# Transposes moved from TensorE to the DMA engines in a pre-norm transformer layer on eight cores

## The chip, the cores and the metric

One Trainium2 chip, eight cores, the same program on each with its own part of the tokens. The metric is the device time of the slowest core in microseconds, as a median over runs. TensorE (PE) multiplies and, here, transposes; VectorE (DVE), ScalarE (ACT) and GpSimd (POOL) work beside it; SyncE (SP), ACT and POOL issue DMAs on queues of their own.

## What is computed

The reference, cut to its core:

```python
x = x + attn(layernorm(x))      # 8 KV heads of 128; 32 query heads in groups of 4
x = x + ffn(layernorm(x))
# attn: q, k, v = x @ wq, x @ wk, x @ wv
#       the queries of a group meet the same k and v; softmax(q k / sqrt(128)) v; @ wo
# ffn:  x @ kernel + bias + B_eff (A_eff x) + B_shared (A_shared x)
#       A_eff, B_eff = gate-weighted sums over 16 LoRAs of rank 32
```

x is 4 x 2048 x 4096 in float32; two cores share a batch row, 1024 tokens each ("own"), and each computes K and V of its neighbour's 1024 tokens ("oth") itself. The kernel computes eight heads of query, where head h takes the sum of wq's four matrices that its group names.

## The kernel before

**Tiles.** 128 tokens x 4096 make a tile. Tiles 0 to 7 are oth, 8 to 15 own, 16 to 23 the own tiles again after attention. A tile is loaded in float32 (xb, 2 MB, two buffers), VectorE takes its statistics (bn1), ScalarE writes it normalised in bfloat16 to xtm (norm1, one buffer), TensorE transposes it in 32 blocks into psS (ln_t), and VectorE and ScalarE copy two quarters each into xc[t // 4] (evac_lt1). xc[3] lies over xc[0], so tiles 12 to 15 can't be written before the last group that reads xc[0], group 29.

**Projections.** A group is 32 matmuls of 512 columns into one of two PSUM banks psP. Groups 0 to 31 are K and V of the oth tokens, in two halves c. A weight slice (1 MB in bfloat16, cast while POOL loads it) goes into a ring of four, later five. T_AFTER names the groups behind which tiles 4 to 11 are transposed; 12 to 15 stand around groups 30 and 31. ScalarE evacuates a K group into koth, a V group into vf; TensorE transposes V in blocks of 128 x 128 (vt_oth, vt_own) and ScalarE copies it into voth and vown.

**Own heads.** 64 steps g, eight per head. A step has three quarter projections of head h; with a lag of five steps the scores, the maximum (DVE), the exponential (ACT), the scaling, 16 transposes of P (pt_half) and, every second step, PV. head_groups gives the order of a head's six groups, FIRST_HEAD for head 0. Wq's slice is the sum of four loads: POOL issues each with accumulation in two halves, each waiting for the one before. Ring slot 4 of head 1's wq is the memory of xtm. From step 8 VectorE sums LoRA's A and B from lraw (32 loads on SP) into lacc and lout; both go out to DRAM (s_tmpa, s_tmpb) and come back as A_cat and B_cat with the shared halves after Wo.

**Wo.** 64 groups of 8 matmuls, eight per tile. VectorE adds each to the x tile (xr) and takes statistics (bn2); SP stores the tile (store_xnew) and loads the one after next into the same buffer (load_xr); ScalarE normalises into x2tm (norm2, one buffer), TensorE transposes after the steps of LN2T_AFTER, ScalarE copies into xn2.

**FFN.** 64 results of 32 matmuls and one LoRA matmul. The first four tiles run before Ax (64 matmuls against A_cat), since they need neither A_cat nor tiles 20 to 23. POOL loads kernel slices (kerb, nine buffers); ACT loads x back (res); SP stores.

Order is written by hand; each engine runs its own program and waits on semaphores. SP's queue before: x tiles, LoRA's loads, then the xr loads and stores, A_cat and B_cat, bias, the outputs.

## Time and profile before

| | us |
|---|---|
| median of 3 runs | 1477.19 (1473.5 to 1477.3) |
| the profiled execution | 1481.19 |
| its span, slowest core (core 6) | 1479.6 |
| spans of the eight cores | 1466.4 to 1479.6 |
| PE / DVE / ACT busy | 1382.7 / 606.0 / 369.5 |

The span runs from the first to the last instruction. In the rows, "PE L645" is TensorE at line 645, "psP<-xc,ring" its output and inputs; PEld is the weight load, SPq a DMA-issuing instruction of SP. A matmul's duration includes its way through the array, so several overlap; times between starts tell the rate. DMA share is the mean busy share of 16 DMA engines and can pass 1 where packets overlap.

### The profile page before, as it was taken

How to read it: one execution, taken by the hardware profiler on the slowest of the kernel's cores; microseconds unless marked ns; L12 is line 12 of the kernel's file. 1: busy time of each engine (PE TensorE's matmuls, PEld its weight loads, DVE VectorE, ACT ScalarE, POOL GpSimd, SP SyncE). 2: the span in 40 equal slices, each digit the busy share in tenths (PEclk: the TensorE clock that was granted, in tenths of full speed). 3: DMA queues.
4: the chain of work that ended last, by engine and by line, in shares of the span. 5: the costliest groups of instructions: out<-in, count | busy, mean ns of one | idle time of the engine just before them, and what ended most of it. 6: DMA issues, size and time to landing. Idle time of an engine off the chain costs nothing.

```text
span 1479.6 us, 20625 instructions; the slowest of 8 cores (1466.4 to 1479.6 us)
## 1 busy us (share of the span) xinstructions
PE 1382.7 (93%) x7936; PEld 701.2 (47%) x7936; DVE 606.0 (41%) x866; ACT 369.5 (25%) x385; POOL 93.3 (6%) x142
## 2 busy tenths in 40 slices
PE   1198999988999999999999999997999999999999
PEld 1144554444455555555555555553444444444443
DVE  3553241020566767765555696730311111111111
ACT  3352341142333333333333346450000000000000
POOL 0000000011110111101110000010000000000000
PEclk9599999998999999999999999998999999999999
DMA  8867674479998998979974547799977376485410
GB/s 212 213 201 182 145 193 113 80 146 152 143 177 157 180 165 160 179 135 144 144 118 70 143 171 232 295 193 219 191 193 159 106 177 135 122 186 117 117 57 36
DMA packets 56366, 231.54 MB, mean 156 GB/s; under 512 B 13840, under 2 KB 13840, under 8 KB 42768
## 3 DMA queue, kind: packets, MB, share of 16 engines
q0 software_dynamic: 23744, 109.59, 47.5%
q1 hardware_dynamic: 23312, 103.86, 20.4%
q10 hardware_dynamic: 9216, 16.78, 4.1%
q8 instruction: 67, 1.10, 0.3%
q14 instruction: 27, 0.22, 0.1%
HBM read 305.70 MB, written 34.08 MB: 230 GB/s over the span
## 4 chain that ended last, share of the span: by engine, by line
PE 84%; DMA 8%; DVE 4%; ACT 2%; issue 1%; DVEq 0%; SPq 0%; ACTq 0%; POOLq 0%
PE psP L645 35%; PE psS L814 15%; PE psP L814 7%; PE psP L787 5%; PE psT L730 4%; PE psS L717 4%; DMA xb<-x_oth 3%; PE psO L742 3%; PE psO L814 3%; PE psT L814 3%; DMA A_cat<-last 3%; DVE stats L486 2%; PE psS L639 2%; ACT xtm L304 2%; PE psS L837 1%
## 5 line engine op out<-in xcount | busy, mean ns | idle before, releaser
L645 PE MATMUL psP<-xc,ring 128*128 128x512 bf16 x2560 | 588.9, 381 | 17.8 <-DVE xc L495 17.8
L645 PEld LDWEIGHTS psP<-xc,ring 128*128 128x128 bf16 x2560 | 245.6, 98 | 290.1 <-issue 23.2
L814 PE MATMUL psS<-kerb,xn2c 128*128 128x512 bf16 x1024 | 226.6, 379 | 0.0
L516 DVE TENSOR_REDUCE asm<-psS 128x1 f32<-128x2048 f32 x64 | 146.5, 2289 | 102.8 <-PE psS L717 102.7
L386 ACT ACTIVATE P<-psS,asm 128x2048 bf16<-128x2048 f32 x64 | 125.9, 1967 | 170.3 <-DVE asm L516 148.9
L814 PEld LDWEIGHTS psS<-kerb,xn2c 128*128 128x128 bf16 x1024 | 97.6, 98 | 120.8 <-issue 7.5
L522 DVE COPY PT<-psT 128x1024 bf16<-128x1024 bf16 x128 | 88.3, 690 | 87.6 <-PE psT L730 87.5
L787 PE MATMUL psP<-wos,O_fm 128*128 128x512 bf16 x512 | 114.4, 379 | 0.3 <-DVE xr L566 0.3
L814 PE MATMUL psP<-kerb,xn2c 128*128 128x512 bf16 x512 | 113.6, 379 | 0.0
L486 DVE BATCH_NORM_STATS2 stats<-xb 128x6 f32<-128x512 f32 x128 | 77.5, 679 | 67.8 <-DMA xb<-x_oth 48.7
L622 DVE TENSOR_TENSOR res<-res,psS 128x512 f32<-128x512 f32 x32 | 22.0, 688 | 182.6 <-PE psS L820 182.6
L639 PE MATMUL psS<-idn,xtm 128*128 128x128 bf16 x512 | 40.8, 252 | 58.7 <-ACT xtm L304 58.3
L730 PEld LDWEIGHTS psT<-idn,P 128*128 128x128 bf16 x1024 | 67.2, 98 | 32.4 <-issue 5.8
L730 PE MATMUL psT<-idn,P 128*128 128x128 bf16 x1024 | 78.0, 219 | 3.1 <-DVE PT L522 3.1
L814 PEld LDWEIGHTS psP<-kerb,xn2c 128*128 128x128 bf16 x512 | 48.9, 98 | 59.8 <-issue 3.2
L787 PEld LDWEIGHTS psP<-wos,O_fm 128*128 128x128 bf16 x512 | 49.3, 98 | 56.7 <-issue 1.2
L614 DVE TENSOR_TENSOR res<-res,bias_sb 128x512 f32<-128x512 f32 x64 | 43.7, 684 | 64.7 <-DMA bias_sb<-bias_b 59.6
L639 PEld LDWEIGHTS psS<-idn,xtm 128*128 128x128 bf16 x512 | 38.2, 116 | 62.3 <-issue 61.1
L304 ACT ACTIVATE xtm<-xb,stats 128x4096 bf16<-128x4096 f32 x16 | 60.8, 3800 | 18.3 <-DVE stats L479 12.9
L880 POOL DMA_DIRECT2D ring<-wq x48 | 42.7, 896 | 253.8 <-DMA ring<-wq 248.6
L814 PE MATMUL psO<-kerb,xn2c 128*128 128x512 bf16 x256 | 57.1, 379 | 0.0
L814 PE MATMUL psT<-kerb,xn2c 128*128 128x512 bf16 x256 | 57.1, 379 | 0.0
(80 smaller groups left out, 872.6 us busy)
## 6 DMA issues: line engine op xcount, KB each, us to landing
ring<-wq POOLq DMA_DIRECT2D x64, 512.0 KB, 9.1
kerb<-ker POOLq DMA_DIRECT2D x32, 1024.0 KB, 20.1
xb<-x_oth SPq DMA_DIRECT2D x8, 2048.0 KB, 11.7
ring<-wk POOLq DMA_DIRECT2D x16, 1024.0 KB, 11.2
ring<-wv POOLq DMA_DIRECT2D x16, 1024.0 KB, 12.4
xb<-x_own SPq DMA_DIRECT2D x8, 2048.0 KB, 9.3
xr<-x_own SPq DMA_DIRECT2D x8, 2048.0 KB, 10.1
s_xnew<-xr SPq DMA_DIRECT2D x8, 2048.0 KB, 9.5
```

What stands on the lines that cost most here:

```text
L304: e.activation(dst, src, AF.Identity, scale=st(t, 4), bias=st(t, 5)).then_inc(a_norm, 1)
L386: e.activation(P[n % 2][:, :], psS[:, :], AF.Exp, bias=nmx[n % 2], accum_out=sexp[n % 2]).then_inc(a_exp, 1)
L486: op = e.bn_stats(st(t, 16 + 6 * k, 6), xb[t % 2][:, k * 512:(k + 1) * 512])
L516: e.tensor_reduce(nmx[n % 2], psS[:, :], AX.X, ALU.max, negate=True).then_inc(v_max, 1)
L522: e.tensor_copy(PT3[:, half * 8:(half + 1) * 8, (m % 2) * 128:(m % 2 + 1) * 128], psT3).then_inc(v_pt, 1)
L639: op = e.transpose(psL[:, g * 1024 + k * 128:g * 1024 + (k + 1) * 128], src[:, kc * 128:(kc + 1) * 128], idn[:, :])
L645: op = e.matmul(psP[gid % 2], w[:, kc * 128:(kc + 1) * 128], x[:, kc * CH:(kc + 1) * CH], start=(kc == 0), stop=(kc == NKC - 1))
L717: op = e.matmul(psS[:, c * 512:(c + 1) * 512], q, kk[:, (c % 2) * CH:(c % 2 + 1) * CH], start=True, stop=True)
L730: op = e.transpose(psTb[:, k * 128:(k + 1) * 128], P[m % 2][:, blk * 128:(blk + 1) * 128], idn[:, :])
L742: op = e.matmul(psO[:, 0:256], v[:, (blk % 8) * 128:(blk % 8 + 1) * 128], PT3[:, blk, :], start=(blk == 0), stop=(blk == 15))
L787: op = e.matmul(psP[w % 2], O_fm[:, hh * TOWN + qt * 128:hh * TOWN + (qt + 1) * 128], wos[cb][:, hh * 512:(hh + 1) * 512], start=(hh == 0) ...
L814: op = e.matmul(cbank[t], xt[:, kc * CH + (t % 4) * 128:kc * CH + (t % 4 + 1) * 128], kerb[j % 9][:, k * 512:(k + 1) * 512], start=(kc == ...
```

## The change

1. Tiles 8 to 23 are transposed by DMA from xtm or x2tm straight into their place (ln_dma on SP, semaphore d_lt), instead of by TensorE and copied out. ScalarE's norm of tile t waits for the DMA transpose of t - 1. Tiles 0 to 7 stay on TensorE, with a new place for tiles 4 to 7 (T_AFTER).
2. All V groups are transposed by DMA from vf (vt_oth and vt_own on SP, d_vt); PV and the next use of vf wait for it.
3. Four x buffers for tiles 0 to 7 and the first four tiles issued at once; tiles 4 to 9 follow when the first weight slice is in. The first weight slice waits for x tile 3, where it waited for tile 1.
4. VectorE copies a tile out before the next tile's statistics from tile 4 on. NORM_AFTER names the groups behind which ScalarE normalises.
5. Head 0 runs K0, V0, Q0, K1, V1, Q1; its second half waits for tile 15's transpose, as do the wq loads of head 1.
6. A_cat has its own memory: VectorE writes LoRA's A into it in step 23 and the shared half, loaded as a 33rd lraw load, in step 40. The trip to DRAM and the two late loads are gone.

```diff
-FIRST_HEAD = [("K", 0), ("V", 0), ("K", 1), ("Q", 0), ("V", 1), ("Q", 1)]
+FIRST_HEAD = [("K", 0), ("V", 0), ("Q", 0), ("K", 1), ("V", 1), ("Q", 1)]
...
-T_AFTER = {0: 4, 1: 5, 2: 6, 3: 7, 9: 8, 11: 9, 13: 10, 15: 11}
-
-LN2T_AFTER = {4: 0, 5: 1, 7: 2, 9: 3, 11: 4, 13: 5, 15: 6}
+T_AFTER = {1: (4,), 2: (5,), 3: (6, 7)}
+
+NORM_AFTER = {0: 4, 6: 9, 8: 10, 10: 11, 12: 12, 29: 13, 30: 14}
...
+    A_cat = sb("A_cat", [128, 2 * 1024], BF16, 203.5)
+
+    xb = [sb(f"xb{i}", [128, D], F32, off) for i, off in enumerate((96, 112, 64, 80))]
...
-            for t in range(16):
+            def load_x(t):
                 src = x_oth if t < 8 else x_own
-                if t >= 2:
-                    e.wait_ge(a_norm, t - 1)
-                e.dma_start(out=xb[t % 2][:, :], in_=src[(t % 8) * 128:(t % 8 + 1) * 128, :]).then_inc(d_x[t % 2], 16)
+                if 4 <= t < 8:
+                    e.wait_ge(a_norm, t - 3)
+                elif t >= 8:
+                    e.wait_ge(a_norm, t - 3 if t < 10 else t - 1)
+                e.dma_start(out=xb[x_buf(t)][:, :], in_=src[(t % 8) * 128:(t % 8 + 1) * 128, :]).then_inc(d_x[x_buf(t)], 16)
+
+            def ln_dma(t):
+                e.wait_ge(a_norm, t + 1)
+                e.dma_start_transpose(out=ln_dst(t), in_=(xtm if t < 16 else x2tm)[:, :]).then_inc(d_lt, 16)
+
+            for t in range(4):
+                load_x(t)
+            e.wait_ge(d_ring[0], 16)
+            def vt_oth(gi):
+                sl, c = OTH[gi]
+                k = V_OTH.index(gi)
+                e.wait_ge(a_grp, gi + 1)
+                e.dma_start_transpose(out=Voth[sl // 2][:, c * CH:(c + 1) * CH].rearrange("p (j d) -> p j d", d=128),
+                                      in_=vf[k % 2][:, :]).then_inc(d_vt[k % 2], 16)
+
+            def vt_own(h, c):
+                e.wait_ge(a_grp, own_group(h, "V", c) + 1)
+                if h >= 2:
+                    e.wait_ge(t_o, 4 * (h - 1))
+                e.dma_start_transpose(out=Vown[h % 2][:, c * CH:(c + 1) * CH].rearrange("p (j d) -> p j d", d=128),
+                                      in_=vf[c][:, :]).then_inc(d_vt[c], 16)
+
+            for t in range(4, 10):
+                load_x(t)
+            vt_oth(1)
+            vt_oth(3)
+            for t, gi in ((8, 5), (9, 7)):
+                ln_dma(t)
+                load_x(t + 2)
+                vt_oth(gi)
+            ln_dma(10)
+            load_x(12)
+            vt_oth(10)
+            ln_dma(11)
+            load_x(13)
+            vt_oth(11)
+            load_x(14)
+            for gi in V_OTH[6:14]:
+                vt_oth(gi)
+            e.wait_ge(t_grp, 30)
+            ln_dma(12)
+            load_x(15)
+            vt_oth(29)
+            ln_dma(13)
+            ln_dma(14)
+            vt_oth(31)
+            ln_dma(15)
 
             e.wait_ge(t_grp, 32)
-            for k in range(32):
+            vt_own(0, 0)
+            vt_own(0, 1)
+            for k in range(33):
+                if k >= 1 and k % 8 == 0:
+                    vt_own(k // 8, 0)
+                    vt_own(k // 8, 1)
...
+                src = lat[k] if k < 16 else lbt[k - 16] if k < 32 else last
+                e.dma_start(out=lraw[k % 2][:, :], in_=src).then_inc(d_lraw[k % 2], 16)
+            for h in range(5, 8):
+                vt_own(h, 0)
+                vt_own(h, 1)
+                if h == 5:
+                    e.wait_ge(v_lout, 2)
+                    e.dma_start(out=s_tmpb.rearrange("r (a c) -> (r a) c", a=4),
+                                in_=lout[:, :]).then_inc(d_tmp, 16)
...
             load_xr(1)
             for qt in (0, 1):
                 store_xnew(qt)
-                e.wait_ge(a_norm, 17 + qt)
+                ln_dma(16 + qt)
                 e.wait_ge(d_xnew[qt], 16)
                 load_xr(qt + 2)
             e.wait_ge(t_pt, 128)
             e.wait_ge(t_o, 32)
             load_xr(4)
             load_xr(5)
-            store_xnew(2)
-            store_xnew(3)
+            for qt in (2, 3):
+                store_xnew(qt)
+                ln_dma(16 + qt)
+            e.wait_ge(d_xnew[2], 16)
+            e.wait_ge(d_xnew[3], 16)
             for qt in (4, 5):
                 store_xnew(qt)
-                e.wait_ge(a_norm, 17 + qt)
+                ln_dma(16 + qt)
                 e.wait_ge(d_xnew[qt], 16)
                 load_xr(qt + 2)
             store_xnew(6)
-            e.wait_ge(a_norm, 23)
+            ln_dma(22)
             e.wait_ge(d_xnew[6], 16)
-            e.wait_ge(d_tmp[0], 16)
-            e.dma_start(out=A3[:, :, 0:32], in_=s_tmpa.rearrange("p (kc r) -> p kc r", r=32)).then_inc(d_acat[0], 16)
-            e.wait_ge(d_tmp[1], 16)
+            e.wait_ge(d_tmp, 16)
             e.dma_start(out=B_cat[0:32, :], in_=s_tmpb).then_inc(d_bcat[0], 16)
             store_xnew(7)
-            e.wait_ge(a_norm, 24)
+            ln_dma(23)
             e.wait_ge(d_xnew[7], 16)
             e.dma_start(out=bias_sb[:, :], in_=bias_b).then_inc(d_bias, 16)
...
+                if 1 <= t <= 8:
                     e.wait_ge(t_lt, 4 * t)
+                elif t > 8:
+                    e.wait_ge(d_lt, lt_dma(t - 1))
                 e.activation(dst, src, AF.Identity, scale=st(t, 4), bias=st(t, 5)).then_inc(a_norm, 1)
 
             def norm1(t):
...
-                        e.wait_ge(t_vt, k - 1)
+                        e.wait_ge(d_vt[k % 2], 16 * (k // 2))
...
+            for gi in range(32):
+                if gi in (2, 3):
+                    norm1(gi + 3)
                 evac_oth(gi)
-                if gi >= 1 and gi - 1 in V_OTH:
-                    evac_vt_oth(gi - 1)
                 if gi in T_AFTER:
-                    evac_lt1(T_AFTER[gi])
-                    norm1(T_AFTER[gi] + 1)
-                if gi == 29:
-                    norm1(13)
-                    evac_lt1(12)
-                    norm1(14)
-                    evac_lt1(13)
-            norm1(15)
-            evac_lt1(14)
-            evac_lt1(15)
-            evac_oth(31)
+                    evac_lt1(T_AFTER[gi][0])
+                if gi in NORM_AFTER:
+                    norm1(NORM_AFTER[gi])
+                if gi == 3:
+                    norm1(7)
+                    evac_lt1(7)
+                    norm1(8)
...
+                if g == 1:
+                    norm1(15)
...
-                    e.wait_ge(t_lt, 4 * (16 + qt))
+                    e.wait_ge(d_lt, lt_dma(15 + qt))
...
-            for t in range(1, 13):
+            for t in (1, 2, 3):
                 bn1(t)
                 evac_lt1(t - 1)
                 ln_scale(t)
-            bn1(13)
-            bn1(14)
-            ln_scale(13)
-            evac_lt1(12)
-            ln_scale(14)
-            evac_lt1(13)
-            bn1(15)
-            evac_lt1(14)
-            ln_scale(15)
-            evac_lt1(15)
+            for t in range(4, 16):
+                if t <= 8:
+                    evac_lt1(t - 1)
+                bn1(t)
+                ln_scale(t)
...
-                    e.tensor_copy(lout[:, :], lacc[:, :]).then_inc(v_lout, 1)
+                    if k == 15:
+                        e.tensor_copy(A3[:, :, 0:32], lacc.rearrange("p (kc r) -> p kc r", r=32)).then_inc(v_lout, 1)
+                    else:
+                        e.tensor_copy(lout[:, :], lacc[:, :]).then_inc(v_lout, 1)
...
+                if g == 40:
+                    e.wait_ge(d_lraw[0], 16 * 17)
+                    e.tensor_copy(A3[:, :, 32:64], lraw[0].rearrange("p (kc r) -> p kc r", r=32)).then_inc(v_lout, 1)
...
+            for gi in range(32):
                 proj_oth(gi, range(32))
-                if gi >= 1 and gi - 1 in V_OTH:
-                    vt_oth(gi - 1)
-                if gi in T_AFTER:
-                    ln_t(T_AFTER[gi], xtm)
-            ln_t(12, xtm)
-            proj_oth(30, range(16))
-            ln_t(13, xtm)
-            proj_oth(30, range(16, 32))
-            vt_oth(29)
-            ln_t(14, xtm)
-            proj_oth(31, range(16))
-            ln_t(15, xtm)
-            proj_oth(31, range(16, 32))
+                for t in T_AFTER.get(gi, ()):
+                    ln_t(t)
...
-                        e.wait_ge(v_lt, 24 + 8 * c)
-                        e.wait_ge(a_lt, 24 + 8 * c)
+                        e.wait_ge(d_lt, lt_dma(11 + 4 * c))
...
-                e.wait_ge(a_vt, 16 + heads_done)
+                e.wait_ge(d_vt[0], 144 + 16 * h)
+                e.wait_ge(d_vt[1], 144 + 16 * h)
...
-            e.wait_ge(a_lt, 48)
+            e.wait_ge(d_lt, lt_dma(19))
...
-            e.wait_ge(d_acat[0], 16)
-            e.wait_ge(d_acat[1], 16)
-            e.wait_ge(a_lt, 64)
+            e.wait_ge(v_lout, 3)
+            e.wait_ge(a_exp, 64)
+            e.wait_ge(d_lt, lt_dma(23))
...
-                    e.wait_ge(t_lt, 64)
+                    e.wait_ge(d_lt, lt_dma(15))
...
-                    e.wait_ge(d_x[1], 16)
-                if n == 1:
-                    e.wait_ge(d_x[1], 32)
+                    e.wait_ge(d_x[3], 16)
```

## Rows read from the trace of the kernel before

**Rows 1.** The page, part 4: the chain that ended last, by engine.
```profile
PE 84%; DMA 8%; DVE 4%; ACT 2%; issue 1%; DVEq 0%; SPq 0%; ACTq 0%; POOLq 0%
```

**Rows 2.** Busy time by stage: us, engines' busy us (instructions), TensorE clock, DMA share, GB/s.
```profile
0.00:75.09 75.09, 13.95 (x128) 13.11 (x129) 33.17 (x68) 24.79 (x18) 2.45 (x8) 0.71 0.86 214
75.09:119.29 44.20, 38.58 (x260) 21.78 (x261) 27.90 (x57) 26.30 (x21) 0.00 (x0) 0.92 0.59 197
119.29:310.60 191.31, 191.31 (x1013) 91.89 (x1013) 38.70 (x76) 48.38 (x55) 9.70 (x17) 0.99 0.62 137
310.60:346.50 35.90, 26.13 (x210) 16.38 (x209) 11.47 (x24) 21.36 (x18) 4.59 (x6) 0.86 0.88 156
346.50:835.00 488.50, 485.39 (x3206) 271.59 (x3204) 298.24 (x327) 168.22 (x204) 57.42 (x77) 1.00 0.88 153
835.00:977.04 142.04, 138.66 (x884) 73.90 (x885) 111.69 (x182) 67.85 (x57) 5.62 (x9) 1.00 0.61 208
977.04:1036.45 59.41, 48.77 (x261) 24.03 (x260) 2.39 (x7) 12.61 (x12) 1.39 (x3) 0.89 1.09 197
1036.45:1479.60 443.15, 439.96 (x1981) 188.48 (x1980) 82.48 (x128) 0.00 (x0) 12.14 (x23) 1.00 0.56 133
```

**Rows 3.** DMA queue q1, page, then window 973 to 1020: packets, MB, share.
```profile
q1 hardware_dynamic: 23312, 103.86, 20.4%
...
q1 hardware_dynamic: 4304, 2.62, 29.4%
```

**Rows 4.** DMA issues: instruction, count, size, median us from issue to landing.
```profile
ring<-wk POOLq DMA_DIRECT2D x16, 1024.0 KB, 11.2
...
out<-res SPq DMA_DIRECT2D x64, 256.0 KB, 2.8
...
A_cat<-s_tmpa SPq DMA_DIRECT2D x1, 256.0 KB, 35.7
```

**Rows 5.** Timeline, 0 to 110 us: start, us, instruction, idle before and releaser.
```profile
12.91 4.84 DVE L486 BATCH_NORM_STATS2 stats<-xb 128x6 f32<-128x512 f32 x8 [12.91 <-DMA xb<-x_oth]
...
19.47 0.67 POOL L862 DMA_DIRECT2D ring<-wk  x1 [18.77 <-DMA xb<-x_oth]
...
27.55 0.21 DVE L479 TENSOR_SCALAR stats<-stats 128x1 f32<-128x1 f32 x1
...
37.07 4.84 DVE L486 BATCH_NORM_STATS2 stats<-xb 128x6 f32<-128x512 f32 x8 [9.30 <-DMA xb<-x_oth]
...
56.62 3.57 PE L639 MATMUL psS<-idn,xtm 128*128 128x128 bf16 x32 [4.15 <-ACT xtm L304]
...
68.02 4.85 DVE L486 BATCH_NORM_STATS2 stats<-xb 128x6 f32<-128x512 f32 x8 [16.07 <-DMA xb<-x_oth]
...
75.09 8.79 PE L645 MATMUL psP<-xc,ring 128*128 128x512 bf16 x32 [14.90 <-DVE xc L495]
```

**Rows 6.** Timeline, Wo stage, tiles 5 and 6.
```profile
945.84 1.95 PE L639 MATMUL psS<-idn,x2tm 128*128 128x128 bf16 x32
...
947.63 13.98 PE L787 MATMUL psP<-wos,O_fm 128*128 128x512 bf16 x64
...
949.70 0.69 DVE L566 TENSOR_TENSOR xr<-xr,psP 128x512 f32<-128x512 f32 x1 [1.29 <-DMA xr<-x_own]
...
951.14 3.80 ACT L420 ACTIVATE x2tm<-xr,stats 128x4096 bf16<-128x4096 f32 x1 [0.73 <-DVE stats L479]
```

**Rows 7.** Timeline of POOL, heads 0 to 2.
```profile
323.02 0.55 POOL L862 DMA_DIRECT2D ring<-wv  x1 [14.92 <-PE psP L645]
...
351.11 0.53 POOL L878 DMA_DIRECT2D ring<-wq  x1 [3.87 <-DMA ring<-wq]
...
383.69 0.86 POOL L880 DMA_DIRECT2D ring<-wq  x1 [2.83 <-PE psP L645]
...
456.29 0.55 POOL L862 DMA_DIRECT2D ring<-wk  x1 [20.51 <-PE psP L645]
```

**Rows 8.** Timeline of TensorE, Ax.
```profile
1019.05 16.47 PE L837 MATMUL psS<-xn2c,A_cat 128*64 128x512 bf16 x64 [10.64 <-DMA A_cat<-last]
```

More of the change, by code:

```diff
@@ L160, in build_nc, with x_buf, x_loads @@
     A3 = A_cat.rearrange("p (kc r) -> p kc r", r=64)
+    def x_buf(t):
+        return t % 4 if t < 8 else t % 2
+    def x_loads(t):
+        return t // 4 + 1 if t < 8 else (t - 8) // 2 + 3
     def st(t, i, n=1):
@@ L183, in build_nc @@
         d_gate = sem("d_gate")
-        d_x = [sem("d_x0"), sem("d_x1")]
+        d_x = [sem(f"d_x{i}") for i in range(4)]
+        d_lt = sem("d_lt")
+        d_vt = [sem("d_vt0"), sem("d_vt1")]
         d_ring = [sem(f"d_ring{i}") for i in range(5)]
@@ L200, in build_nc @@
         t_grp = sem("t_grp")
-        t_vt = sem("t_vt")
         t_s = sem("t_s")
@@ L744, in pv @@
                 op.then_inc(t_o, 1)
-            def vt_own(h):
-                e.wait_ge(a_grp, own_group(h, "V", 1) + 1)
-                if h == 0:
-                    e.wait_ge(a_vt, 16)
-                else:
-                    e.wait_ge(a_o, 4 * h)
-                for k in range(8):
-                    op = e.transpose(psOb[:, k * 128:(k + 1) * 128], vf[k // 4][:, (k % 4) * 128:(k % 4 + 1) * 128],
-                                     idn[:, :])
-                op.then_inc(t_vt, 1)
             for g in range(64):
```

106 lines of the change are left out of this document (19 added, 87 removed).

## The prediction, made before the changed kernel ran

> **What bounds the kernel now.** The chain that ended last is read first: TensorE holds 84% of it, DMA 8% [rows 1]. TensorE work taken away is thus time taken away, except where something else ends the wait. The stages follow [rows 2]: 75.1 us up to the first projection, 44.2 for the first four groups, 191.3 for groups 4 to 29, 35.9 for tiles 12 to 15 and groups 30 and 31, 488.5 for the own heads, 142.0 for Wo, 59.4 for the first four FFN tiles and Ax, 443.2 for the rest. TensorE is busy throughout from 119 to 310 and nearly so in the heads and in Wo; it idles 61 us in the first stage, 5.6 in the second, 9.8 in the fourth and 10.6 in the seventh. The same rows give the DMA engines' share: 0.86 at the start, 0.88 in the fourth and fifth stages, 1.09 in the seventh. So the work moves from the busiest engine to queues that are full in places, and the issue is how late a DMA transpose ends.
>
> **The price of a DMA transpose.** The trace has none, and no copy from SBUF to SBUF. One tile is 1 MB. From below: queue q1 moved 103.86 MB in 20.4% of 16 engines' 1479.6 us [rows 3], 46.5 engine-us per MB, so a tile as a plain copy keeps all 16 engines for 3.0 us (W). From above: a tile in 128-column blocks is 128 x 32 = 4096 pieces, as many as A_cat's load has. Q1 in the window 973 to 1020 took 29.4% of 752 engine-us = 221 for 2.62 MB and 4304 packets [rows 3]; some 110 are ordinary bytes, 111 the small packets, 27 ns each. That makes W = 6.9 us. I take W = 5, between the two. A 256 KB store lands in 2.8 us [rows 4], of which 0.7 is movement by the first rate: 2 us of latency. Beside other traffic I stretch W by 1.4, so T = 2 + 1.4W: 6 us, 9 us (taken), 12 us. The far end is A_cat's own time to landing, 35.7 us [rows 4].
> The Trainium skill (DMA: Bandwidth & Descriptors, Latency and other measured facts) gives DMA transposes an effective 261 GB/s; by it W would be 4.0 us, and the sum below some 11 us better. The Trainium skill (VectorE: DVE Perf Modes, The three transpose paths) gives 1309 ns for one 128x128 block by DMA against 390 ns on TensorE, which speaks against the change: 32 blocks in turn would be an estimated 42 us per tile. No row shows either.
>
> **Start, -19.** Tile 0 lands at 12.9, tile 1 at 18.8 [rows 5]: one tile per 5.9 us, so four queued at once are in at about 31. Now tile 2 is in only at 37.1 and tile 4, on which VectorE waits before it copies tile 3 out, at 68.0 [rows 5]. With both waits gone, tile 2's statistics start when tile 1's scale is written, at 27.8; from tile 2's statistics (37.07) to the end of tile 3's transposes (56.62 + 3.57) is 23.1 us, and two copies add 1.9. First projection: 27.8 + 25.0 = 53 instead of 75. The first weight slice waits for all four tiles (31) and lands by about 42 (11.2 us [rows 4]), hidden; if x were not in before 42 this would begin to show. Slices 1 to 3 and tiles 4 to 7 then want some 20 + 24 us of the queues while PE has four groups of 7; I give 3 of the 22 us back.
>
> **Groups 4 to 29, -11.** 26 groups of 6.91 us are 179.7, against 191.3. What goes is four tiles' transposes (1.79 us each, 945.84 to 947.63 [rows 6]) and most V transposes (56 ns each). ScalarE's norm of a tile now waits for the transpose before it (one xtm), and evacuations queue behind it. Norms 9 to 12 come every two groups, 13.8 us, and need T + 3.9 = 13 (the norm is 3.80 [rows 6]): just hidden; from T = 10 each costs its excess. I leave 1 us.
>
> **Tiles 12 to 15, -5.** Let A be the end of group 29. Transpose 12 starts there (xc[3] lies on xc[0]); then norm, transpose, three times; x15's load (6 us) sits between the first two in SP's queue, some 4 us. Tile 15 is in at A + 4T + 3 x 3.9 + 4 = A + 52. The groups that don't need it (30, 31, K0, V0, Q0) fill 5 x 6.91 = 34.6, so PE stalls S = 4T - 19 = 17 us. That also covers Q0, which moves from fourth to third: its last load landed 28.1 us after the V slice went out at the end of group 30 (323.0 to 351.1 [rows 7]), and it is now wanted 20.7 after: 7 us late, a floor under S. Without the change this stretch is 35.9, with it 13.8 + 17. Head 1's Q loads now wait for transpose 15, as its ring slot is xtm; the last of them went out 32.6 us after the first of its half (351.11 to 383.69) and a load takes 9.1 [rows 4, 7], 42 us where some 48 are left. V0's evacuation and the scores wait on nothing later.
>
> **Own heads, -3.** 64 V transposes at 56 ns are 3.6 us. A V group's transposes (128 KB each, 3 to 6 us) have 1.6 steps of 7.6 us (488.5 / 64) before PV. SP waits for V groups amid LoRA's loads, which are two slots ahead. The two copies into A_cat lie on VectorE, busy 298 of 488 us [rows 2]. Half a microsecond is left for misses.
>
> **Wo, -3.** Seven tiles' transposes go, 12.5 us. But the load of x tile 6 already came 1.3 us late, behind the store of tile 4 from the same buffer [rows 6]. Tile time falls by 1.8, and the transpose (7 us with contention) goes into SP's queue ahead of that load: 1.3 + 1.8 + 7, less 2 that PSUM's second bank hides, is 8; tile 7 and tiles 2 and 3 another 2. ScalarE's chain T + 3.9 fits in 13.8 here too.
>
> **First FFN tiles and Ax, -13.** Now PE waits 10.6 us for A_cat (35.7 us to land for one half [rows 4]) and Ax then runs in 16.5 us instead of 64 x 0.216 = 13.8 [rows 8]. The floor is 27.6 + 13.8 + 0.9 = 42.3. Tile 23's transpose stands behind transpose 22, the store of tile 7 (6 us) and eight kernel loads on the other queue. SP's share there I put at 45% (A_cat and B_cat, near 14 us of movement, took 36). Tile 5's norm ended 9 us after the tile's last matmul (945.84 to 954.94 [rows 6]); tile 6's thus ends at -5, counted from Wo's end. Transpose 22 (5 / 0.45 = 11 us) is moved by +6, the store (6.1 / 0.45) by +19.5, transpose 23 by +30.5 and landed near +32, against +27.6: 4 us stall. So 46.5 for 59.4.
>
> **Sum.** -19 - 11 - 5 - 3 - 3 - 13 = -54. The profiled execution took 1481.2 us, its slowest core's span 1479.6: 1427. It was 4.0 above the median, 1477.2, from which the sum gives 1423. I predict 1425.
>
> **Rivals.** *Short transposes* (W = 3, T = 6): S = 7 by Q0 (-15), groups 4 to 29 -11.6, Wo -6.5, FFN -17: -73, 1406. For: SBUF to SBUF leaves HBM out. Against: 4096 small pieces.
> *Queues full* (W as forecast, but weights and kernel slices come late too): SP's transposes take POOL's share where it is 0.88 to 1.09; Q0's chain in the first head goes from 7 us late to about 20, one head slips 5, kernel loads 2 and 3 each come 5 late: -54 + 30, 1453. For: POOL waits for ring<-wq at every step (3.87 us there). Against: once per head it waits 20.5 us for a free slot [rows 7].
> *Slower: the single xtm/x2tm buffer becomes the pace.* Norm, transpose, norm for 16 tiles. At T = 16: groups 9 to 12 +5, S = 45 (+23), Wo 7 x (19.9 - 13.8) = 43 on 142 (+31), FFN +9, own -3, start -19: +46 less 6 for what PE drops between, +35 to +40, about 1515. The sum crosses zero near T = 14. At T = 36, the A_cat row, it would be some 1870. For: two stages at full DMA; against: it needs twice W's upper bound. The Trainium skill's 1309 ns per block (VectorE: DVE Perf Modes, The three transpose paths) belongs to this case; the A_cat price has 0.02 of its chance.
> *It doesn't do what it says*: the four x tiles don't land sooner, since eight cores load at once. The start then gives 8 instead of 19: 1436, inside the forecast.
>
> **How the numbers follow.** Forecast (T 7.5 to 10.5, about 8 us of time per us of T: 1410 to 1442) 0.44; short 0.20; full queues 0.18; slower by the buffer 0.14, with most of it between T = 14 and 16; cases that cancel 0.04. The measurement can tell some 0.3%, 4.4 us. Faster 0.82, same 0.04, slower 0.14. The range runs from 1398 (short, with the start at its full 22 and a little more) to 1476 (full queues, to T = 12 to 13), which leaves out most of the slow case and a few per cent below.
>
> **What would show it.** PE's first projection at 53; group 4 near 100; transposes landing in about 9 us, V's in 3 to 6; PE idle some 17 us between Q0 and K1 of head 0, released by tile 15's transpose; Wo at 139 with VectorE waiting for xr at tiles 6 and 7; no wait for A_cat and one of about 4 us for tile 23. It is wrong if T is outside 6 to 12 or if PE stalls on weights that waited behind transposes.

## The result, and the profile after

Before, the median was 1477.24 us; the changed kernel takes 1660.34 us (median of 4 runs, 1644.03 to 1695.65). The ratio is 1.121, with a 95% interval of 1.109 to 1.134; it leaves disturbed executions out and so is not quite the quotient of the medians. The forecast was 1425 us, range 1398 to 1476, with 0.14 on slower. The change went the other way from the forecast. The profiled execution took 1644.0 us, its slowest core's span (core 1) was 1642.5.

First the page of the changed kernel: the chain that ended last, and the two DMA queues. They answer to [rows 1] and [rows 3].

```profile
PE 64%; DMA 23%; ACT 4%; DVE 3%; another core or an unknown queue 3%; issue 2%; SPq 1%; DVEq 0%; ACTq 0%; POOLq 0%
...
q0 software_dynamic: 19632, 109.32, 42.4%
q1 hardware_dynamic: 102656, 124.84, 31.4%
```

TensorE's share fell from 84 to 64%, and DMA's rose from 8 to 23%. Queue q1 carries 102656 packets where it carried 23312.

The stages again, columns as in [rows 2], cut at the same places of the work:

```profile
0.00:53.60 53.60, 14.24 (x129) 13.39 (x130) 27.91 (x56) 24.48 (x17) 2.46 (x8) 0.84 0.85 220
53.60:116.87 63.27, 41.78 (x256) 23.71 (x257) 30.39 (x61) 25.81 (x20) 0.00 (x0) 0.84 0.74 217
116.87:362.10 245.23, 182.05 (x825) 81.49 (x826) 31.63 (x67) 34.04 (x35) 9.69 (x17) 0.87 0.96 128
362.10:375.90 13.80, 13.80 (x65) 6.27 (x64) 5.70 (x12) 4.51 (x4) 2.33 (x3) 1.00 0.97 167
375.90:961.70 585.80, 493.03 (x3157) 271.97 (x3156) 304.20 (x342) 169.03 (x201) 59.06 (x80) 0.92 0.86 139
961.70:1122.29 160.59, 133.02 (x693) 64.05 (x693) 112.71 (x184) 45.61 (x33) 5.28 (x10) 0.94 0.87 252
1122.29:1199.27 76.98, 45.16 (x196) 20.51 (x197) 2.97 (x8) 5.18 (x4) 0.00 (x0) 0.78 0.90 198
1199.27:1642.50 443.23, 439.95 (x1981) 188.45 (x1980) 80.56 (x126) 0.00 (x0) 12.15 (x23) 1.00 0.52 126
```

| stage | before | forecast | after |
|---|---|---|---|
| to the first projection | 75.1 | 53 | 53.6 |
| groups 0 to 3 | 44.2 | 47 | 63.3 |
| groups 4 to 29 | 191.3 | 180.3 | 245.2 |
| groups 30, 31 and the wait for tiles 12 to 15 | 35.9 | 30.8 | 13.8 + 45.7 |
| own heads without that wait | 488.5 | 485.5 | 540.1 |
| Wo | 142.0 | 139 | 160.6 |
| first FFN tiles and Ax | 59.4 | 46.5 | 77.0 |
| rest | 443.2 | 443.2 | 443.2 |

The start came as forecast. All the stages between it and the last one took longer than forecast. In groups 4 to 29 the DMA engines' share rose from 0.62 to 0.96, while the rate fell from 137 to 128 GB/s: the engines are busy nearly all the time, and move less.

Now the timeline of SyncE's queue in the changed kernel, the tile transposes (start, duration of the instruction on SyncE, engine, line, operation). A row marked x2 runs from the start of the first instruction to the end of the second, with the wait between them:

```profile
124.92 34.85 SPq L252 DMA_TRANSPOSE xc<-xtm  x1
188.71 6.16 SPq L252 DMA_TRANSPOSE xc<-xtm  x1
201.12 27.77 SPq L252 DMA_TRANSPOSE xc<-xtm  x1
244.11 5.58 SPq L252 DMA_TRANSPOSE xc<-xtm  x1
...
378.15 56.47 SPq L252 DMA_TRANSPOSE xc<-xtm  x2
440.50 4.88 SPq L252 DMA_TRANSPOSE xc<-xtm  x1
...
1113.41 47.83 SPq L252 DMA_TRANSPOSE xn2c<-x2tm  x1
1167.30 12.36 SPq L252 DMA_TRANSPOSE xn2c<-x2tm  x1
```

Some take 5 or 6 us, the last one 12, and some 28 to 48; of the 56.47 the transpose of tile 13 has 45.49. The price isn't one number. GpSimd's timeline says what lay beside the first of them, tile 8:

```profile
124.48 0.53 POOL L849 DMA_DIRECT2D ring<-wk  x1 [89.20 <-PE psP L674]
131.39 0.53 POOL L849 DMA_DIRECT2D ring<-wv  x1 [6.37 <-PE psP L674]
138.29 0.53 POOL L849 DMA_DIRECT2D ring<-wk  x1 [6.38 <-PE psP L674]
145.20 0.53 POOL L849 DMA_DIRECT2D ring<-wv  x1 [6.38 <-PE psP L674]
```

Four weight slices of 1 MB, one 0.4 us before the transpose and three behind it. ScalarE's timeline then shows when the buffer xtm came free (norms of tiles 9, 11 and 14), and TensorE's who waited for that:

```profile
184.84 3.80 ACT L372 ACTIVATE xtm<-xb,stats 128x4096 bf16<-128x4096 f32 x1 [46.30 <-DMA xc<-xtm]
...
240.24 3.80 ACT L372 ACTIVATE xtm<-xb,stats 128x4096 bf16<-128x4096 f32 x1 [30.63 <-DMA xc<-xtm]
...
425.78 3.80 ACT L372 ACTIVATE xtm<-xb,stats 128x4096 bf16<-128x4096 f32 x1 [49.33 <-DMA xc<-xtm]
```

```profile
189.26 29.92 PE L674 MATMUL psP<-xc,ring 128*128 128x512 bf16 x128 [37.70 <-ACT vf L391]
244.66 140.04 PE L674 MATMUL psP<-xc,ring 128*128 128x512 bf16 x640 [25.48 <-ACT vf L391]
430.42 16.70 PE L674 MATMUL psP<-xc,ring 128*128 128x512 bf16 x64 [45.72 <-ACT vf L391]
...
563.66 1.87 PE L748 MATMUL psO<-PT,voth 128*128 128x256 bf16 x8 [24.50 <-DMA vown<-vf]
...
1181.89 16.44 PE L824 MATMUL psS<-xn2c,A_cat 128*64 128x512 bf16 x64 [31.82 <-DMA xn2c<-x2tm]
```

Read together: tile 8's transpose was issued at 124.92; norm 9, which overwrites its buffer, could begin only at 184.84, 59.9 us later. In ScalarE's in-order program the evacuation of a projection group stands behind that norm, and TensorE, with both PSUM banks full, waits 37.70 us "for ACT vf". The releaser named is ScalarE; the cause is one step further back, a DMA. The three waits of this kind are 108.9 us. PV waits for V groups twice (43.5 us together), Wo for xr in four places (22.4), Ax for tile 23 (31.8). These waits are 206.6 us. Against them stand the 10.6 us for A_cat that went, and some 36 us of transposes taken off TensorE (16 tiles at 1.79, 128 blocks of V at 0.056): 160, and the span grew by 162.9. So the time went into waiting for late DMA transposes, not into work.

### The profile page after: what moved, and what is told of

The parts are those of the page before. It is cut to its first block, busy times and chain, and to the rows that moved or that the text cites. A ratio compares the mean times of both kernels' runs of the same rounds, so it can differ in the third digit from the quotient of the medians.

```text
span 1642.5 us, 19160 instructions; the slowest of 8 cores (1599.6 to 1642.5 us)
## 1 busy us (share of the span) xinstructions
PE 1363.0 (83%) x7296; PEld 669.8 (41%) x7296; DVE 596.1 (36%) x851; ACT 308.7 (19%) x313; POOL 91.0 (6%) x141
## 3 DMA queue, kind: packets, MB, share of 16 engines
q1 hardware_dynamic: 102656, 124.84, 31.4%
## 4 chain that ended last, share of the span: by engine, by line
PE 64%; DMA 23%; ACT 4%; DVE 3%; another core or an unknown queue 3%; issue 2%; SPq 1%; DVEq 0%; ACTq 0%; POOLq 0%
PE psP L674 26%; PE psS L803 14%; DMA xc<-xtm 7%; PE psP L803 6%; DMA xn2c<-x2tm 6%; DMA vown<-vf 4%; PE psO L748 3%; PE psS L724 3%; PE psT L735 3%; PE psO L803 3%; PE psT L803 3%; DMA xb<-x_oth 3%; DMA xr<-x_own 3%; ACT xtm L372 2%
## 5 line engine op out<-in xcount | busy, mean ns | idle before, releaser
L674 PE MATMUL psP<-xc,ring 128*128 128x512 bf16 x2560 | 591.7, 383 | 112.2 <-ACT vf L391 108.9
L778 PE MATMUL psP<-wos,O_fm 128*128 128x512 bf16 x512 | 118.3, 389 | 22.4 <-DVE xr L599 22.4
L522 DVE BATCH_NORM_STATS2 stats<-xb 128x6 f32<-128x512 f32 x128 | 77.5, 678 | 138.7 <-DMA xb<-x_own 113.8
L668 PE MATMUL psS<-idn,xtm 128*128 128x128 bf16 x256 | 25.6, 290 | 58.0 <-ACT xtm L372 58.0
L748 PE MATMUL psO<-PT,voth 128*128 128x256 bf16 x256 | 34.8, 281 | 44.8 <-DMA vown<-vf 43.5
L513 DVE RECIPROCAL stats<-stats 128x1 f32<-128x1 f32 x24 | 3.8, 160 | 160.6 <-ACT stats L366 157.9
## 6 DMA issues: line engine op xcount, KB each, us to landing
ring<-wk POOLq DMA_DIRECT2D x16, 1024.0 KB, 17.6
```

Of the source, the lines that this page charges most:

```text
L522: op = e.bn_stats(st(t, 16 + 6 * k, 6), xb[x_buf(t)][:, k * 512:(k + 1) * 512])
L674: op = e.matmul(psP[gid % 2], w[:, kc * 128:(kc + 1) * 128], x[:, kc * CH:(kc + 1) * CH], start=(kc == 0), stop=(kc == NKC - 1))
L748: op = e.matmul(psO[:, 0:256], v[:, (blk % 8) * 128:(blk % 8 + 1) * 128], PT3[:, blk, :], start=(blk == 0), stop=(blk == 15))
L778: op = e.matmul(psP[w % 2], O_fm[:, hh * TOWN + qt * 128:hh * TOWN + (qt + 1) * 128], wos[cb][:, hh * 512:(hh + 1) * 512], start=(hh == 0) ...
```

## Experiments

**1. The price by itself.** At the end of the kernel before, when its last stores have landed, seven phases follow one another, with the time of each taken from the trace: one tile transpose (T); four cast loads of 1 MB (C); both (TC); four plain loads of 2 MB (F); both (TF); one V transpose (V); four cast loads and a V transpose (VC). The run's time contains the probe and is no verdict on anything.

```diff
+        pr_dst = ...
+        phases = ("T", "C", "TC", "F", "TF", "V", "VC")
+                if who == "SP" and ph[0] == "T":
+                    e.dma_start_transpose(out=pr_dst.rearrange("p (kc t) -> p kc t", t=128),
+                                          in_=kerb[0][:, :]).then_inc(q_t, 16)
...
+                    if who == "POOL" and "C" in ph:
+                        e.dma_start(out=pr_c[i][:, :], in_=ker[i, 0]).then_inc(q_c[i], 16)
```

> The kernel before, with a probe behind its last output: seven phases, each begun when the one before has landed. T: one DMA transpose of a 128x4096 tile on SP. C: four 1 MB cast loads on POOL. TC: both together. F: four plain 2 MB loads on ACT's queue. TF: transpose beside these. V: a 128x512 transpose. VC: it beside four cast loads. The output is as before; the time is that of before plus the probe, some 150 to 250 us. Theory A (mixing): a transpose lands in about 8 us alone, but only when the cast loads beside it are nearly done: T 8, C 30, TC 45 or more for the transpose (longer than T and C after each other, as the engines lose throughput by changing between queues); V 3 alone, over 20 beside the loads. Rival B (the transpose is erratic by itself or by what SP does, whatever runs beside it): T already 20 or more, or TC at most 15. Rival C (any load does it): TF as long as TC; if only cast loads do it, TF at most 20.

The DMA view of phase T, then of phase TC, then one line of that of phase VC:

```profile
DMA packets 4128, 1.05 MB, mean 140 GB/s; under 512 B 4128, under 2 KB 4128, under 8 KB 4128
...
pr_dst<-kerb SPq DMA_TRANSPOSE x1, 6.8
```

```profile
DMA packets 4704, 5.24 MB, mean 113 GB/s; under 512 B 4192, under 2 KB 4192, under 8 KB 4192
...
pr_c<-ker POOLq DMA_DIRECT2D x4, 1024.0 KB, 36.5
pr_dst<-kerb SPq DMA_TRANSPOSE x1, 46.4
```

```profile
pr_dst<-kerb SPq DMA_TRANSPOSE x1, 6.7
```

Alone a tile lands in 6.8 us, in 4128 packets of some 256 bytes (1.05 MB / 4128). Four cast loads alone take 28 us. Together the transpose lands after 46.4 us, more than the 35 of one after the other, and the loads' median goes from 19.0 to 36.5. On the eight cores it was 46.4 to 51.3. SyncE's instruction itself lasts 41.65 us, so what stands behind it in the queue waits too. Beside four plain loads (29 us alone) the transpose lands at 32.5 and the loads don't suffer (20.3 against 20.1). A V group alone takes 2.5 us, and in phase VC, issued half a microsecond ahead of the four cast loads, 6.7 (5.6 to 6.7 on the eight cores). Over 20 was expected: this part of the expectation missed, and the probe doesn't reproduce the late V transposes of the kernel.

**2. Which companion does it.** The same probe with other phases: one transpose with one and with two cast loads, with four accumulating loads of 512 KB, two transposes with two accumulating loads and a cast load, one with four stores.

> A second probe behind the last output of the kernel before; the first phase (four cast loads) only fills buffers. Then: one tile transpose alone; beside one 1 MB cast load; beside two; four accumulating 512 KB loads alone; a transpose beside these four; two transposes beside two accumulating loads and one cast load, as at tiles 13 and 14; four plain 2 MB stores on ACT's queue alone; a transpose beside these. Theory A (transpose and queued loads finish together, and the pair takes longer than the sum): alone 6.8; one load 16 to 20; two 25 to 30; accumulating loads worst, since each alone already takes 9 us for 512 KB and their packets hold the engine longest: 45 or more for the transpose beside four, 60 or more for the two beside three; beside stores as beside plain loads, no longer than the stores, about 27 to 33. Rival (a fixed delay, whatever is queued): the same 40 us in every mixed phase.

With one cast load beside it the transpose and the load end together after some 27 us on the slowest core, where the transpose alone takes 7 and a weight slice of that size lands in 11.2 by the median [rows 4]; with two cast loads it is 35.8. The cores differ: with one load four of them took 19.5 to 20.6 us and four 27.1 to 28.9, with two 27.7 to 38.8. The view of the phase with one load, on the slowest core:

```profile
DMA packets 4272, 2.10 MB, mean 76 GB/s; under 512 B 4144, under 2 KB 4144, under 8 KB 4144
...
pr_c<-ker POOLq DMA_DIRECT2D x1, 1024.0 KB, 25.1
```

Beside accumulating loads it was 25.0 (those alone 18.4), beside stores 26.6 (those alone 25.5), and two transposes with two accumulating loads and a cast load took 26.8: the sum or less. My expectation that accumulating loads would be the worst companion missed. Cast loads alone beside a transpose are, and one is enough to pass the sum; but the last mix had a cast load in it too and didn't pass it, so a cast load is not the whole condition.

**3. The parts, one at a time.** Each is the kernel before with one part of the change. The V groups by DMA alone, tiles on TensorE:

```diff
-            def evac_vt_oth(gi): ...
+            def vt_oth(gi):
+                e.wait_ge(a_grp, gi + 1)
+                e.dma_start_transpose(out=Voth[...], in_=vf[k % 2][:, :]).then_inc(d_vt[k % 2], 16)
+            def vt_own(h, c): ...
```

> The kernel before with all V groups transposed by DMA and nothing else changed. Theory A: V's transposes land late whenever POOL has several loads queued; one or two waits of 20 to 25 us at PV of the first heads, some waits of vf in groups 0 to 31, less the 7 us of TensorE: 1490 to 1520. Rival B (V's transposes are harmless, the tiles' do the damage): 1468 to 1474.

1.018 (1.012 to 1.024). Its waits of TensorE:

```profile
PE psO L746 <- DMA vown<-vf: 24.7, 3, 21.6
```

Of three waits for V groups one takes 21.6 us, and most groups pass unseen: in the kernel the transposes of 128 KB are as erratic as those of 1 MB. Tiles 8 to 15 alone, with the norms' places and head 0's order:

```diff
-T_AFTER = {0: 4, 1: 5, 2: 6, 3: 7, 9: 8, 11: 9, 13: 10, 15: 11}
+T_AFTER = {0: 4, 1: 5, 2: 6, 3: 7}
+NORM_AFTER = {6: 9, 8: 10, 10: 11, 12: 12, 29: 13, 30: 14}
+            def ln_dma(t): ...
```

> The kernel before with tiles 8 to 15 alone transposed by DMA, with the places of their norms and the order of head 0 from the change; V, tiles 16 to 23, the start and A_cat as before. Theory A: of the changed kernel's loss up to PV of head 0 (38 + 25 + 46 us of PE waits, less 22 and 12 us of transposes and waits that go) the larger part is here: 1520 to 1560. Rival (V's transposes ahead in SP's queue made the tiles late): 1450 to 1480.

1.039 (1.036 to 1.041). Tiles 13 to 15 are one block on SyncE, of which tile 13 has 48.57 us and the other two under 5 each. TensorE waited for the buffer, 53.0 us behind tile 13 and 36.8 behind tile 9:

```profile
354.56 73.44 SPq L244 DMA_TRANSPOSE xc<-xtm  x3
```

```profile
PE psO L670 <- ACT vf L344: 53.0, 1, 53.0
...
PE psP L648 <- ACT koth L339: 36.8, 1, 36.8
```

Tiles 16 to 23 alone, with A_cat loaded as before:

```diff
+                ln_dma(16 + qt)
...
-                if k in LN2T_AFTER:
-                    ln_t(16 + LN2T_AFTER[k], x2tm)
```

> The kernel before with tiles 16 to 23 transposed by DMA and nothing else changed. Theory A: tile 22's transpose meets the kernel loads and lands 40 to 50 us after its issue, tile 23 follows, so Ax starts some 20 us later than before; with the late xr loads in Wo 15 to 20 more, A_cat's own wait hidden beneath: 1505 to 1520. Rival B: the transposes land in 8 to 12 us here, 12.5 us of TensorE go, 10 come back at the xr loads: 1470 to 1480.

1.038 (1.036 to 1.040), 1535 us where Theory A gave 1505 to 1520: 46.2 us for tile 23 ahead of Ax, and 22.9 for xr in Wo. A_cat in SBUF alone:

```diff
-    A_cat = sb("A_cat", [128, 2 * 1024], BF16, 96)
+    A_cat = sb("A_cat", [128, 2 * 1024], BF16, 203.5)
...
+                        e.tensor_copy(A3[:, :, 0:32], lacc.rearrange("p (kc r) -> p kc r", r=32)).then_inc(v_lout, 1)
```

> The kernel before with A_cat kept in SBUF and nothing else. The 10.6 us wait for A_cat goes, and Ax runs at the full clock (13.8 instead of 16.5): -13 us, 1464. Rival: tile 23's transposes on TensorE or B_cat take the place of the wait, or the kernel loads, which stood behind the small packets, come no sooner: 1470 to 1477.

0.992 (0.990 to 0.994), 1469.1 us where 1464 was expected. Ax starts without a wait and takes 14.00 us (13.8 forecast). The start alone, no transpose by DMA:

```diff
-    xb = [sb("xb0", [128, D], F32, 96), sb("xb1", [128, D], F32, 112)]
+    xb = [sb(f"xb{i}", [128, D], F32, off) for i, off in enumerate((96, 112, 64, 80))]
...
-                if n == 1:
-                    e.wait_ge(d_x[1], 32)
```

> The kernel before with the new start alone: four x buffers, four tiles at once, tile t copied out before t+1's statistics, tiles 4 to 7 transposed after groups 1, 2, 3, 3; nothing is transposed by DMA. First group near 53 us. Theory A: the 19 us that groups 0 to 3 lost in the changed kernel came from x tiles 4 to 7 that wait for the first weight slice and then share the engines with three more, so it is lost here too: group 4 starts at 115 to 118 instead of 119, time 1470 to 1476. Rival: it was lost to V's first transposes on SP; then group 4 starts near 100 and the time is 1455 to 1460.

1.0005 (0.997 to 1.004). The first projection is at 53.35, as forecast, and group 4 at 118.70, where before it was at 119.3. All 22 us are given back within four groups. The product of the five ratios is 1.09 and the whole is 1.12. The parts share SyncE's queue, which may make up the difference; no run shows it.

**4. Why the start gives it back.** Either the loads of tiles 4 to 7 and of slices 1 to 3 fight for the queues, or VectorE's order paces: from tile 4 on the change puts the copy of a tile's transposes ahead of the next tile's statistics. The first test gives x the queues first. The second also reverses that order, and with it puts ScalarE's norms and TensorE's transposes of tiles 4 to 7 back where they stood before, after groups 0 to 3; its edit is shown against the first test.

```diff
+                if 1 <= n <= 3:
+                    e.wait_ge(d_x[n - 1], 32)
```

> The new start with x ahead of the weights: x tiles 4 to 7 don't wait for slice 0, and slices 1, 2, 3 wait for x tiles 4, 5, 6. All transposes on TensorE. If the 19 us of groups 0 to 3 are lost to x tiles 4 to 7 that come late, group 4 starts near 97 to 103 and the time falls by 15 to 20 us, 1457 to 1463. If the engines' rate alone limits the first 120 us (eight tiles and four slices), it stays at 115 to 119 and the time at 1474 to 1480.

```diff
-                if 4 <= t <= 8:
+                if t == 4:
                     evac_lt1(t - 1)
                 bn1(t)
-                if not 4 <= t <= 8:
+                if t != 4:
                     evac_lt1(t - 1)
```

> The start of the run before (x ahead of weights), but VectorE takes the statistics of tiles 5 to 8 before it copies the tile before them out, as in the kernel before, and tiles 4 to 7 are transposed after groups 0 to 3 again. Theory: in the changed kernel, and with x ahead of the weights, tiles 5 to 7 follow each other at 12.9 us because copy, statistics (4.84), scale, norm (3.80) and transpose stand in one chain; with the statistics ahead the chain is some 8 us, group 4 starts near 100 to 104 and the time falls by 13 to 18 us, 1461 to 1467. Rival (the DMA rate holds the tiles back): group 4 stays at 114 to 117, time 1475 to 1480.

VectorE's statistics of tiles 4 to 7, first with x ahead alone, then with the order reversed:

```profile
49.62 4.84 DVE L503 BATCH_NORM_STATS2 stats<-xb 128x6 f32<-128x512 f32 x8
75.65 4.83 DVE L503 BATCH_NORM_STATS2 stats<-xb 128x6 f32<-128x512 f32 x8
88.54 4.83 DVE L503 BATCH_NORM_STATS2 stats<-xb 128x6 f32<-128x512 f32 x8
101.11 4.84 DVE L503 BATCH_NORM_STATS2 stats<-xb 128x6 f32<-128x512 f32 x8
```

```profile
50.99 4.83 DVE L495 BATCH_NORM_STATS2 stats<-xb 128x6 f32<-128x512 f32 x8
57.40 4.84 DVE L495 BATCH_NORM_STATS2 stats<-xb 128x6 f32<-128x512 f32 x8
66.54 4.84 DVE L495 BATCH_NORM_STATS2 stats<-xb 128x6 f32<-128x512 f32 x8
78.17 4.84 DVE L495 BATCH_NORM_STATS2 stats<-xb 128x6 f32<-128x512 f32 x8 [0.83 <-DMA xb<-x_oth]
```

Tile 4 is in early both times. In the first tile 5 follows after 26.0 us, tiles 6 and 7 after 12.9 and 12.6 more, and none of them waits for data: copy, statistics, norm and transposes of one tile stand in a circle. Group 4 starts at 116.77, where 97 to 103 was expected, and the kernel is at 0.999 (0.9975 to 1.0002). In the second they come every 6 to 12 us, group 4 starts at 104.30, and the kernel is at 0.987 (0.984 to 0.990). The order was the cause; the transfers were not. Which of the three engines' orders counts most isn't separated, as the second test moves them together.

**5. A version that beats both.** The reordered start and A_cat in SBUF, every transpose on TensorE.

> The start of the run before with A_cat kept in SBUF; all transposes on TensorE. Both parts stand far apart, so their gains add: A_cat alone gave 11 us, the start 13 to 18: 1448 to 1456. If the start gives nothing, 1469.

0.981 (0.979 to 0.983), 1451.2 us.

**6. Taking the collisions away.** The probe shows what cast loads do to a transpose; whether they are the cause in the kernel needs the kernel. In the changed kernel GpSimd holds slices 4, 7, 8 and 9 until tiles 8 to 11 are transposed.

```diff
+GATE = {4: 8, 7: 9, 8: 10, 9: 11}
...
+                if n in GATE:
+                    e.wait_ge(d_lt, lt_dma(GATE[n]))
```

> The changed kernel, but POOL holds back weight slice 4 until tile 8's transpose has landed, slice 7 until tile 9's, slice 8 until tile 10's, slice 9 until tile 11's. Nothing else changes; slices come later, none is needed within 12 us. Theory A (a tile's transpose lands only when the loads queued beside it are done): transposes 8 to 11 land in 7 to 10 us, the waits of 38 and 25 us after groups 8 and 12 go, the time falls by 50 to 65 us to 1590 to 1610. Rival (late for a reason of its own, or for V's and x's traffic on SP's own queue): the waits stay, time 1640 to 1670.

1.109 (1.105 to 1.114). The time expected, 1590 to 1610 us, missed: it was 1642, and the intervals of 1.109 and of the changed kernel's 1.121 overlap, so no gain is shown. Tile 8's transpose landed in 7.0 us, but those of tiles 9 to 11 in 15 to 20, as the slice that was let go stood beside the next one. TensorE's waits behind them fell from 63 to some 20 us, but the one for tiles 12 to 15 was 83.4 us on the slowest core and 52 to 73 on the others, where it was 46 to 65 in the changed kernel. SyncE's instructions for tiles 13 and 14:

```profile
340.08 93.14 SPq L254 DMA_TRANSPOSE xc<-xtm  x2
```

Tile 13 has 73.47 of it and landed after 84.2. Beside them ran x15's load, two Q quarters and a K slice; a V slice, issued 8 us before tile 13's transpose, came first. The DMA engines in that stretch, 340 to 434:

```profile
DMA packets 9380, 7.44 MB, mean 79 GB/s; under 512 B 8612, under 2 KB 8612, under 8 KB 9117
...
q1 hardware_dynamic: 8652, 4.26, 96.0%
q0 software_dynamic: 723, 3.13, 29.7%
```

One queue or the other is busy throughout, and they move 79 GB/s. This left a doubt: had the hold cured anything, or only moved a slowness that the kernel has anyway? So the last two Q quarters of head 0, too, wait for tile 15:

```diff
+            e.wait_ge(d_lt, lt_dma(15))
             add_wq(0, 2)
             add_wq(0, 3)
```

> The changed kernel with two kinds of holds on GpSimd's queue: weight slices 4, 7, 8 and 9 wait for the transposes of tiles 8 to 11, as in the run with holds before; and new, the third and fourth accumulating quarters of head 0's Q wait for tile 15's transpose, so that tiles 12 to 15 are transposed with nothing of GpSimd's beside them (only x15's plain load stays, in SyncE's own queue). Collision theory (a tile transpose costs 7 us by itself and its length comes from the loads beside it): SyncE's issues of tiles 13 to 15 fall from 93 us for two to 5 to 7 each; from the end of group 29, tile 15 is in after 4 x 7 + 3 x 3.9 + 4 = 44 us, the two Q quarters then want 2 x 9.2 more, and groups 30, 31, K0 and V0 cover 27.6, so PE stalls some 35 us in all where it stalled 83: 1.070 to 1.080 times before, from 1.109. Rival (the transposes are slow inside the kernel whatever lies beside them, through the other cores or the order of the queues): the two issues stay at 40 us and more, PE's stall stays at 80 and the held quarters come on top: 1.11 to 1.13.

1.081 (1.075 to 1.088). In place of the 93 us stand, for tiles 13 and 14 and then for tile 15:

```profile
345.17 21.83 SPq L254 DMA_TRANSPOSE xc<-xtm  x2
372.86 4.87 SPq L254 DMA_TRANSPOSE xc<-xtm  x1
```

```profile
400.98 16.45 PE L676 MATMUL psP<-xc,ring 128*128 128x512 bf16 x64 [28.34 <-DMA ring<-wq]
```

and the DMA view of 345 to 378 has

```profile
xc<-xtm SPq DMA_TRANSPOSE x3, 6.9
```

Same transposes, same x15, no GpSimd load: 21.8 us instead of 93.1, ScalarE's norm between them included. The median to landing is 6.9 us, the price of the probe; tile 13, beside x15's load, took 12.9. TensorE's stall is 3.9 + 10.5 for the buffer and 28.3 for the Q quarters held back, 42.7 in all; 35 was expected and 83 the rival's. So the loads beside them are the cause. Which of the loads held back did it here, the Q quarters or the K slice, the run doesn't separate. And with kernel slices 4 to 8 held for tile 23:

```diff
+                    if j == 4:
+                        e.wait_ge(d_lt, lt_dma(23))
```

> As the one before, and besides kernel slices 4 to 8 of the FFN stage wait for tile 23's transpose. Collision theory: transposes 22 and 23 then lie only beside slices 1 to 3, Ax's wait falls from about 30 to about 14 us, a further 0.8 to 1.5% less: 1.055 to 1.068. The V groups' transposes (worth 1.8% alone), the start (19 us of stage time) and the xr loads of Wo (10 to 15 us) are not touched, so it stays slower than before under the collision theory too: the floor of that is 1.04. Rival (slow whatever lies beside): Ax's wait stays at 30 us and the held slices add their own 5 to 15: 1.12 to 1.14.

1.065 (1.058 to 1.071). The transpose of tile 22:

```profile
1085.06 19.74 SPq L254 DMA_TRANSPOSE xn2c<-x2tm  x1
```

It lasted 47.83 us in the changed kernel, and Ax waits 2.2 us instead of 31.8 (2.2 to 8.8 on the eight cores, where it was 31.8 to 38.8). The same hold on a kernel with only tiles 16 to 23 by DMA and A_cat in SBUF:

> A_cat in SBUF, tiles 16 to 23 transposed by DMA, and POOL holds back kernel loads 4 to 8 until tile 23's transpose has landed (they are first needed some 70 us after Wo). Theory A: transpose 22 meets only loads 1 to 3 and lands in 15 to 25 us instead of 50, transpose 23 about 8 us after its issue, so Ax starts without a wait or with less than 8 us; Wo keeps its 15 us loss at the xr loads; 1465 to 1480, against 1535 for tiles 16 to 23 by DMA alone. Rival (the late transposes don't come from the loads beside them): 1515 to 1535.

1.012 (1.009 to 1.015), where tiles 16 to 23 alone gave 1.038; that is 1496 us, where 1465 to 1480 was expected. On core 0 Ax waits 14.1 us (46.2 there, under 8 expected), xr still 19.9. Part of that gain is A_cat's own 0.8%. So holds take back nearly half of the 12%, and no version tried with DMA transposes of tiles comes under 1.0.

The traces of all eight cores of the changed kernel say the same without a hold. Of its 128 tile transposes 44 were issued while a weight or kernel slice was in flight: they landed after 11 to 66 us, with a median of 44. The other 84 landed after a median of 6.9 and at most 20.4. So a slice in flight at the issue isn't the whole condition: with the first holds one of 81 such took 74.7, tile 13's on core 3, beside Q quarters and a K slice issued 14.7 us behind it. For the V groups this doesn't sort them: 107 issued with no slice in flight took up to 38.5 us, 149 with one up to 38.6. Why V's transposes are late stays open.

## Why the prediction was wrong

**What bounds the kernel, right for the kernel before.** The issue was, as said, how late a DMA transpose ends, and by it TensorE's share of the chain that ended last fell to 64%. TensorE's busy time went down by 19.7 us, from 1382.7 to 1363.0, where some 36 us were taken off it; the next paragraphs show where it came back, at a lower granted clock.

**The price W, right.** I took W = 5, T = 7 alone; 6.8 was measured. The Trainium skill (DMA: Bandwidth & Descriptors, Latency and other measured facts) gives an effective 261 GB/s with a non-contiguous middle dimension. Phase T stays below that: its view shows 208 to 225 GB/s in the time slices that the transpose filled, 218 for most, so W is 4.8. The Trainium skill (VectorE: DVE Perf Modes, The three transpose paths) gives 1309 ns per block, by which a tile would take an estimated 42 us. Here 32 blocks took 6.8 us, 0.21 each. The measurement decides, and by it the rival that I had tied to that figure had the right direction and the wrong reason.

**"Beside other traffic I stretch W by 1.4", the step that failed.** A factor supposes a share of the bandwidth. The transpose in phase TC took 6.8 times as long as alone, longer than everything queued one after the other, and in the kernel up to 60 us (66 on another core). What is in flight beside it decides: with no cast load in flight SyncE's instruction mostly lasts 5 to 6 us (12.4 for tile 23, beside a store and ScalarE's loads), and with cast loads issued in the 10 us before it 19 to 48. My own bound from the row of A_cat (35.7 us for 256 KB, with small packets, beside GpSimd's loads [rows 4]) was the nearest row in kind, and I gave it 0.02. It was no curiosity of A_cat's, it was the case.

**"Groups 4 to 29, -11", missed by 65.** The criterion held: 13.8 us per norm and "from T = 10 each costs its excess". But T was 60 for tile 8 and 39 for tile 10 (201.12 to 240.24), and below 9 for tiles 9 and 11. Two waits, 63.2 us, are nearly the whole of it.

**"Tiles 12 to 15, S = 17", missed by 29.** S was 45.7, with 47.6 us for tile 13 alone (378.15 to 425.78). The chain was right and T was not: with the T measured (7.9, 47.6, 6.9 and 6.9) my sum for tile 15, four T, three norms and 4 us, gives A + 84.9, and tile 15 was in 85.3 us after A (362.1 to 447.4).

**"Half a microsecond is left for misses" in the own heads, missed by 55.** The waits for V groups are 43.5 of it. Alone a V group takes 2.5 us; the medians in the changed kernel are 11.9 for V of the other tokens and 5.5 for the own ones, but the worst took 34.7. A median tells nothing here; the tail pays. A further 11 us is TensorE's own time in that stage, 493.0 us busy where 485.4 less 3.6 was forecast, at a granted clock of 0.92 instead of 1.00.

**"Wo, -3", missed by 21.** The place was right (xr late, at four tiles), but the 10 us priced were 22.4, as the transposes ahead of the loads in SyncE's queue took up to 19.4. Most of the rest is TensorE, busy for 133.0 us where 138.7 less 12.5 was forecast, at a granted clock of 0.94 where it was 1.00.

**"First FFN tiles and Ax": A_cat's part right, tile 23 "4 us stall" was 31.8.** SyncE's share at 45% gave 11 us for transpose 22; it took 47.8, and the store and transpose 23 stood behind it.

**"I give 3 of the 22 us back" in the start, missed by 16.** I had costed transfers and TensorE's groups, not the order of VectorE and its neighbours. The diff moves the copy ahead of the statistics from tile 4 on; this makes a circle of some 12.9 us per tile around one xtm. It was to be read in the diff. Experiment 4 shows it, with the three engines' orders taken together.

**The rivals.** "The single xtm/x2tm buffer becomes the pace" is what happened, by its mechanism (norm behind transpose, evacuation behind norm, TensorE behind that). It was priced at T = 16 for every tile, 1515; in truth most took 7 to 9 us, and five (tiles 8, 10, 13, 18 and 22) 20 to 60. "Queues full" (weights come late too) plays no part in the changed kernel: TensorE waits for no weight slice on the slowest core, though the slices' median to landing went from 11.2 to 17.6 us (wk); that the waits for the buffer hide it is my reading, not shown.

## What to carry to other kernels

Price a transfer that is to run beside others by the nearest row in kind that ran beside others, not by its bytes, and price its tail, not its median: one late one stops the engine if only one buffer stands behind it. A DMA transpose of a tile belongs where no cast load is in flight beside it, or with a hold on the other queue that is cheaper than what it saves; here TensorE's 1.8 us per tile was cheaper. When a reorder frees one engine, walk through every in-order program that the diff touches for circles of length one, before counting transfers.
